# A new common order of steps for all engines, with the products of probabilities and values in twos

## The diff under test

The words of ORDER are put in another sequence for all engines. The steps are the same, except that T01, T02 and T03 are now done as T41, T42 and T43 one pass of the loop earlier, and D-12 and D-13 as D32 and D33. VectorE gets one more wait before it writes the rotary table of a row: that the last tile of the row before has been rotated.

```diff
@@ -592,17 +592,17 @@
 
 
 ORDER = """
-P10 D-12 T01 P11 T02 T03 A-10 D-13 A-11 O-10 T10 N10 S00 V-12
-P12 V-13 E00 D00 P13 D01 E01 A-12 T11 P14 N11 E02 E03 P15
-V00 O-11 A-13 S01 T12 V01 D02 D03 W00 A00 A01 S10 T13 V02
-P20 P21 E10 D10 V03 D11 E11 W01 N20 O00 S11 T20 E12 V10
-A02 M00 A03 V11 P22 D12 O01 E13 D13 P23 T21 O10 R00 P24
-A10 A11 P25 N21 V12 S20 T22 G00 V13 A12 U00 E20 P30 D20
-P31 T23 E21 G01 D21 A13 U01 T30 G02 N30 S21 P32 V20 E22
-U02 P33 V21 O11 E23 P34 P35 D22 N31 T31 G03 T32 U03 G04
-S30 P40 E30 D23 V22 U04 P41 D30 O20 A20 P42 A21 T33 E31
-V23 D31 P43 G05 A22 V30 P44 N40 N41 T40 H05 A23 S31 O21
-V31 P45 Y00 E32 E33 Y01
+S00 P10 P11 O-10 A-10 A-11 D00 V-12 V-13 E00 P12 O-11 P13 E01
+P14 N10 A-12 A-13 N11 T10 P15 V00 E02 D01 S01 W00 T11 T12
+P20 D02 E03 V01 A00 D03 P21 P22 S10 V02 W01 E10 T13 D10
+V03 O00 E11 N20 A01 M00 D11 V10 A02 S11 T20 T21 A03 V11
+E12 O01 D12 P23 R00 E13 A10 D13 A11 P24 N21 T22 V12 P25
+S20 G00 U00 T23 G01 P30 E20 O10 U01 D20 P31 V13 E21 D21
+G02 U02 T30 G03 N30 S21 V20 P32 A12 A13 E22 D22 U03 P33
+E23 V21 G04 O11 P34 U04 T31 P35 P40 P41 G05 A20 A21 D23
+N31 V22 H05 T32 N40 S30 P42 V23 O20 D30 P43 T33 E30 Y00
+D31 E31 T40 A22 A23 T41 N41 S31 T42 V30 E32 E33 P44 V31
+D32 P45 T43 O21 D33 Y01
 """
 
 
@@ -1059,6 +1059,8 @@
 
                     pair = i + t // TILES
                     dve.wait_ge(scale_loaded.sem, scale_loaded.at(layer(i, step), 0))
+                    if u > 0:
+                        dve.wait_ge(rot_ready.sem, rot_ready.at(u - 1, 4))
                     dve.tensor_tensor(v.table[:], v.rotary[:], bcast(v.qk_scale[:].unsqueeze(1), (P, TILES, 4 * DH)), ALU.mult).then_inc(table_ready.sem, 1)
                     dve.wait_ge(table_ready.sem, table_ready.at(pair, 1))
                 if kind == "P" and c < 4:
```

## What the kernel has to compute

```python
for i in range(6):
    x = attn_layer(shift_tokens(x), Wqkv[i], q_scale[i], k_scale[i], Wo[i]) + x
    x = ffn_layer(shift_tokens(x), ln_g[i], ln_b[i], W1[i], b1[i], W2[i], b2[i]) + x
...
def attn_layer(x, Wqkv, qs, ksc, Wo):
    q, k, v = heads(x @ Wqkv)                    # 256 -> 3 * 1024
    q = l2norm(q) * qs
    k = l2norm(k) * ksc
    q = q * cos * scale + rotate_half(q) * sin * scale
    k = k * cos / scale + rotate_half(k) * sin / scale
    sim = q @ [window before, own window].T * 8  # masked: causal, at most 64 back
    out = softmax(sim) @ v
    return out @ Wo                              # 1024 -> 256
def ffn_layer(x, g, bln, W1, b1, W2, b2):
    xn = layernorm(x) * g + bln
    a, gate = split(xn @ W1 + b1)                # 256 -> 2 * 682
    return a * gelu(gate) @ W2 + b2
```

## Where the time went without the edit

| | |
|---|---|
| median of 3 runs | 3303.68 us |
| profiled execution, its own time | 3302.24 us |
| its span | 3300.5 us |
| TensorE busy | 3042.7 us (92%) |
| ScalarE busy | 2018.8 us (61%) |
| VectorE busy | 1979.9 us (60%) |
| GpSimd busy | 1336.7 us (40%) |

### Its profile

One profiled execution on the slowest core, in us unless ns is written; L12 is line 12 of the kernel. 1 busy time (PEld: TensorE's weight loads), 2 busy tenths in 40 slices (PEclk: granted clock), 3 DMA queues, 4 the chain that ended last, 5 costly groups with the idle time before them and its releaser, 6 DMA issues. The chain is left out here.

```text
span 3300.5 us, 61897 instructions
## 1 busy us (share of the span) xinstructions
PE 3042.7 (92%) x22720; PEld 1934.0 (59%) x22720; DVE 1979.9 (60%) x3416; ACT 2018.8 (61%) x5498; POOL 1336.7 (40%) x1426
## 2 busy tenths in 40 slices
PE   3545579999999999999999999999999999999997
PEld 1222256666666666666666666666666666666663
DVE  5566557565666665656666555656666656566652
ACT  2223256766776676676677667667766766766770
POOL 5730035444444444434444444444444444344430
PEclk7666689999999999999999999999999999999999
DMA  8820010000201000100002010002010001000001
GB/s 287 297 95 6 6 40 1 1 1 3 78 1 40 1 3 27 52 12 29 2 3 78 1 40 1 1 3 78 1 40 1 3 27 52 12 29 1 1 1 51
DMA packets 37793, 116.41 MB, mean 35 GB/s; under 512 B 4164, under 2 KB 15616, under 8 KB 29312
## 3 DMA queue, kind: packets, MB, share of 16 engines
q1 hardware_dynamic: 37504, 112.56, 9.8%
HBM read 76.90 MB, written 35.65 MB: 34 GB/s over the span
## 5 line engine op out<-in xcount | busy, mean ns | idle before, releaser
L876 PE MATMUL pj<-wqkv,xs 128*128 128x512 f32 x3456 | 954.7, 417 | 16.4 <-POOL xs L833 16.4
L837 POOL TENSOR_TENSOR qk<-qk,rot_b 128x512 f32<-128x512 f32 x384 | 491.1, 1279 | 1049.1 <-DVE qk L1075 1042.8
L876 PEld LDWEIGHTS pj<-wqkv,xs 128*128 128x128 f32 x3456 | 627.8, 190 | 206.0 <-issue 68.3
L1025 ACT ACTIVATE probs<-sc,nb,rn 128x128 f32<-128x128 f32 x1536 | 680.9, 461 | 34.7 <-DVE nb L1090 33.6
L960 PE MATMUL pj<-xc,ffw 128*128 128x512 f32 x1056 | 498.2, 599 | 3.7 <-DVE xc L1118 3.7
L992 ACT ACTIVATE sq<-pj 128x512 f32<-128x512 f32 x384 | 230.0, 599 | 372.5 <-PE pj L876 372.5
L849 POOL TENSOR_TENSOR probs<-probs,rs 128x512 f32<-128x512 f32 x384 | 397.6, 1041 | 107.6 <-DVE rs L1098 107.5
L844 POOL TENSOR_TENSOR qk<-qk,rn 128x512 f32<-128x512 f32 x192 | 199.3, 1043 | 418.3 <-ACT rn L1009 418.3
L1072 DVE TENSOR_TENSOR rot_b<-pj,table 128x512 f32<-128x512 f32 x384 | 260.6, 679 | 170.0 <-ACT sq L992 168.6
L1087 DVE TENSOR_REDUCE mx<-sc 128x8 f32<-128x1024 f32 x192 | 234.6, 1222 | 197.0 <-PE sc L910 194.8
L940 PE MATMUL pj<-oT,ffw 128*128 128x512 f32 x768 | 337.5, 592 | 0.8 <-DVE oT L1103 0.8
(11 more groups left out here) (162 smaller groups left out, 4323.5 us busy)
## 6 DMA issues: line engine op xcount, KB each, us to landing
parts<-wqkv SPq DMA_DIRECT2D x30, 1024.0 KB, 4.9
wqkv<-parts SPq DMA_DIRECT2D x30, 1024.0 KB, 5.5
ffw<-in_Wqkv SPq DMA_DIRECT2D x36, 512.0 KB, 5.7
ffw<-in_W SPq DMA_DIRECT2D x12, 704.0 KB
ffw<-in_Wo SPq DMA_DIRECT2D x6, 1024.0 KB
ffw<-in_W SPq DMA_DIRECT2D x6, 640.0 KB
x<-in_xT SPq DMA_DIRECT2D x2, 1024.0 KB, 6.5
kept<-x SPq DMA_DIRECT2D x8, 256.0 KB, 2.1
```

Source lines behind the costliest of these rows:

```text
L837: pool.tensor_tensor(v.qk[:, c, :], v.qk[:, c, :], v.rot_b[:, c % 2, :], ALU.add).then_inc(sum_ready.sem, 1)
L876: mm = pe.matmul(pj[slot][:], v.xs[:, t % 2, xp, k, :], v.wqkv[:, c, wp, k, :], start=(n == 0 and k == 0), stop=(n == 2 and k == KC - 1))
L1025: x = act.activation(v.probs[:, c % 2, n * P:(n + 1) * P], sc[:, e, pair * P:(pair + 1) * P], ACT.Exp, bias=v.nb[:, m, e, pair:pair + 1], ...
```

## A guess before measuring

TensorE, busy for all 400 us from 1800 to 2200, was taken as the bound. Pairs save 0.75 us per row, lost S places leave 0.5 to 0.55; over 24 rows 12 to 13 us, giving 3291 us (3278 to 3309).

## Measured

New time over old: 0.9938, so faster.

The new order takes 3281.07 us (median of four runs, 3275.23 to 3286.69) where the kernel before took 3302.18 us (3296.36 to 3305.57) in the runs beside it. The ratio is 0.9938, with a 95% interval of 0.9914 to 0.9961: 0.6% faster, 21 us. The profiled execution took 3286.69 us with a span of 3284.9 us, 15.6 us less than the span before; it was the slowest of the four.

A forecast was written before the change was run, and what follows sets the result against it.

The forecast's parts named there:

- The cause: On TensorE, two A steps in a row take 1.08 us, not twice 0.62; six pairs per row instead of three.
- One pair: Two A steps together on TensorE: 0.16 us less for themselves plus 0.09 on the step ahead, about 0.25 us saved.
- A score step S behind an A step: On TensorE, two of three such places are lost; if each shared one switch, about 0.1 us each is given back.
- The rest of TensorE's sequence is neutral: TensorE's other steps: about as many projections next to each other and the same steps in all, so no gain or loss.
- The strongest way to the other side: ScalarE empties the one score bank 1.2 us late before S20 in every row: 29 us added, 3320 us.
- The extra wait of VectorE: VectorE's new wait before the table is written is for work done long before and costs nothing.

## Review

### Why the prediction was nearly right, and too small

The forecast was 3291 us, 12 to 13 us saved; the kernel took 3281 us, 21 us saved, inside the range of 3278 to 3309 us.

**The cause held.** The gain comes from A steps (probabilities times values) standing in twos. With three of the new order's pairs split again and all else kept, the row that repeats (the steps of one batch row in one layer, on TensorE) went from 116.09 to 116.93 us, and the kernel took 3300.3 us, a ratio of 0.9997 to the kernel before. With four pairs made in the old order and nothing else moved, it went from 116.89 to 115.64 us and the kernel took 3275.0 us. TensorE shows no idle time in the repeated rows of these traces; what a pair saves is time lost inside its busy share, around the place where products over 128 by 128 of the array give way to products over 128 by 64 and back. The Trainium skill's TensorEngine Tiling (Array Packing), Key Properties, says that changing the tiling mode drains TensorE. These traces agree in so far as time is lost at such places, about 0.3 us for one visit to the narrower shape and back; that a drain is what takes it they can't show. A run that changed nothing but the shapes next to each other supports the cause: with the 42-row products of two neighbouring steps put side by side the row fell by 0.39 us.

**One pair was priced at 0.25 us; it measured 0.31 us.** With four pairs made in the old order the row fell by 1.25 us. (The three that were split again gave 0.28 us each, but one of the A steps then stood behind the 42-row end of the last feed-forward product, Y, and shared a change with it.) The forecast counted the shorter A steps (two take 1.09 us, a lone one 0.62) and the 0.09 us on the step ahead, and left out the step behind: a transpose takes about 0.06 us more behind an A step than behind a wide one, a feed-forward step (G or U) about 0.10 us (1.82 in place of 1.72). Three pairs are worth 0.94 us per row, not 0.75.

**A score step S behind an A step was priced at 0.1 us; it measured 0.19 us.** The new order loses two of three such places. With a lone A step moved directly ahead of an S step, the row fell from 116.09 to 115.90 us. By that one measurement two lost places cost about 0.38 us per row, not 0.2. These two misses, 0.19 us too little saved and 0.18 us too little lost, nearly cancel, which was luck.

**"The rest of TensorE's sequence is neutral" was the step that failed.** Pairs (-0.94) and lost neighbours (+0.38) give -0.56 us per row, and -0.80 was measured. The missing 0.24 us lies almost wholly around Y00 and Y01, the two halves of the last feed-forward product, each of which ends on products over only 42 rows. In the old order Y01 stood directly behind Y00 and took 5.54 us; the new order puts them apart and each takes 5.44, 0.10 us less. The transpose that now stands behind Y00 takes 0.06 us more for it. A P step (projection) stood behind Y01 and took 1.50 us where a P behind a P takes 1.40; that 0.10 us is gone. An S step stands behind Y01 instead, and Y does not pay the 0.09 us that projections, transposes and gate products pay ahead of an S. Together that is -0.10 + 0.06 - 0.10 - 0.09 = -0.23 us, read from the steps' starts; the new order has not been run without this part, and 0.01 us stays open. That it is the 42 rows and not the loop was shown twice: with a P step moved behind Y inside the loop, the same loss appeared there (1.51 us) and the row kept its length, and with the 42-row products of the two Y steps put together the row fell by 0.39 us without any step moved.

**The strongest way to the other side did not happen.** The forecast feared that ScalarE would empty the one score bank late, by 1.2 us per row at one of the eight S steps (S20). In the stretch from 1800 to 2200 us TensorE was busy for all 400 us after the change too. ScalarE's work fell by 45 us over the kernel, with fewer changes between the exponential and the Gelu tables, but that did not set the time: with that smaller work and three pairs split the kernel took 3300.3 us, and with ScalarE's work nearly as before (2014.8 us) the old order with four more pairs was the fastest kernel measured, 3275.0 us.

**The extra wait of VectorE cost nothing that can be seen.** The forecast gave it no cost. The new order with three pairs split keeps that wait, and its row of 116.93 us is within 0.04 us of the 116.89 before.

### What to carry to other kernels

When TensorE is busy from end to end and still the target, measure steps from start to start, sorted by what stands ahead and behind: here 0.8 us of a 117 us row could be moved without taking out one matmul. Put products that use the same part of the array next to each other, count a product over the last few rows of a contraction (here 42 of the feed-forward's 682) as a shape of its own, and check the order of the sum inside a step (which chunk comes first) as well as the order of the steps. A busy share of 100% in the profile does not say that the time can't fall.

### What the runs showed of the hardware that was not expected

- A P step takes 1.40 us behind another P step, 1.48 behind a transpose and 1.50 behind an A step or behind Y; it takes 0.09 us more when an A or S step follows. The 0.08 us between the first two is no loss to the row: a transpose takes 0.36 us ahead of a P step and 0.44 ahead of another step over 128 rows and 128 columns, so the two steps together take as long as two that follow their own kind. A step's price needs both neighbours.
- The twelve product records of one Y step, two of them over 42 rows, take 5.44 us, where twelve at the 0.43 us of the output projection (seven in 3.00 us in the trace after) would take 5.16 us, and putting the 42-row ones of two steps side by side saved 0.39 us per row, more than the 0.31 us of a pair of A steps.
- The steady row is very regular: in each trace its 20 repeats had the same length within 0.01 us, while the time of whole executions spread by 4 to 12 us over the runs of one kernel. The row's length from the trace told apart a change of 0.04 us (0.8 us over the 20 repeats) that whole times could not. The Trainium skill's Perfetto Trace Analysis, Tensor Engine Instruction (MATMUL, LD_WEIGHTS), says that the end of a matmul in the profile is estimated from its size; in these traces the records of neighbouring steps do overlap (a P record of 1.65 us beside a step of 1.58), so all prices here use starts only.
